# Attention: semaphores per head for scores, masks and exponentials, and the second chunk's row maxima moved from ScalarE's to SyncE's queue

## What was changed

TensorE's score products, VectorE's masks and ScalarE's exponentials now signal once for each head, and each waits for the head that it reads; the exponential and the mask are one instruction for each head, in the order in which the ring's banks are freed, where two neighbouring banks were one instruction before. A product that takes over a bank of a score waits for that head's exponential alone. An exponential of one column at ScalarE's start comes ahead of the row maxima. Of the two chunks whose maxima are stored and fetched ahead of the loop, the first stays with ScalarE, and the second goes to SyncE, which then waits for its landing before it issues the loads of the second pair of heads (it waited for the first score).

```diff
--- before.py
+++ after.py
@@ -667,12 +667,16 @@
             pair = sorted((2 * i % RING_BANKS, (2 * i + 1) % RING_BANKS))
             self.banks[product] = pair
             self.freed[product] = [user.get(b) for b in pair]
-            user.update({b: product for b in pair})
+            user.update({b: (*product, h) for h, b in enumerate(pair)})
         self.age = {product: i for i, product in enumerate(self.order)}
 
     def heads(self, product):
 
-        return sorted(range(2), key=lambda h: self.age.get(self.freed[product][h], -1))
+        return sorted(range(2), key=lambda h: self.age[self.freed[product][h][:2]] if self.freed[product][h] else -1)
+
+    def score_done(self, g, h):
+
+        return 2 * g + self.heads(("score", g)).index(h) + 1
 
     def parts(self, ring, product):
 
@@ -799,6 +803,7 @@
         split = turned[:].rearrange("p (t a h) -> p a h t", t=TT, h=2)[:, 0:2]
         rows = [st.sb(f"rows{i}", [P, TT, HD]) for i in range(2)]
         att = st.sb("att", [P, 2, CH])
+        warm = st.sb("warm", [P, 1])
         ring = st.ps("ring", [P, RING_BANKS, CH])
         rg = ScoreRing()
         outp = st.ps("outp", [P, CH])
@@ -826,6 +831,12 @@
                 eng.dma_start(rows_d[n, r, :].rearrange("(t b q) -> b t q", t=TT, q=HD), rows[n % 2][r:P:HD, :, :]
                               ).then_inc(rows_stored[n % 2], 16)
 
+        def fetch_rows(eng, n):
+            p, c = divmod(n, NCH)
+            eng.wait_ge(rows_stored[n % 2], (n // 2 + 1) * 64)
+            eng.dma_start(qs[p % 2][SROWS:SROWS + 2, :, c * CH:(c + 1) * CH].bitcast(F32),
+                          rows_d[n].rearrange("(a h) q -> a h q", h=2)).then_inc(row_in[n % 2], 16)
+
         def stored_at(n):
 
             made = step_of_unit(min(last_unit_of(n) + (MAX_LAG if last_unit_of(n) >= FIRST_LEAD else 0), NG - 1))
@@ -834,8 +845,8 @@
         def fetched_at(n):
             return min(stored_at(n) + FETCH_LAG, first_step_of(n) - FETCH_BEFORE) if stored_at(n) >= 0 else -1
 
-        def masks_until(g):
-            return sum(on_diagonal(i) for i in range(g + 1))
+        def masks_before(g):
+            return sum(on_diagonal(i) for i in range(g))
 
         def load_values(eng, p):
             eng.dma_start(vs[p % 2][:, :, HD:3 * HD], v_d[:, p * 2 * HD:(p + 1) * 2 * HD].rearrange(
@@ -863,7 +874,9 @@
 
             load_values(sp, 0)
             router.load(sp)
-            sp.wait_ge(scored, 1)
+            store_rows(sp, 1)
+            fetch_rows(sp, 1)
+            sp.wait_ge(row_in[1], 16)
             queries(1, first)
             queries(1, late)
             keys(1, whole)
@@ -881,7 +894,7 @@
                     keys(p + 1, whole)
                     load_values(sp, p + 1)
                 if g % NS == NS - QT and p + 2 < NPAIR:
-                    sp.wait_ge(scored, p * NS + NS - QT)
+                    sp.wait_ge(scored, 2 * (p * NS + NS - QT))
                     queries(p + 2, first)
             store(NPAIR - 1, NCH - 1)
 
@@ -893,7 +906,7 @@
                 if before and before[0] == "unit":
                     pe.wait_ge(unit_taken, before[1] + 1)
                 if before and before[0] == "score":
-                    pe.wait_ge(exped, before[1] + 1)
+                    pe.wait_ge(exped, rg.score_done(*before[1:]))
 
             def unit_product(v):
                 p, (t, g) = v // NS, UNITS[v % NS]
@@ -928,13 +941,13 @@
                     wait_freed(("score", g), h)
                     last = pe.matmul(out[h][:, start:CH], ks[par][:, h, kt * P:(kt + 1) * P],
                                      qs[par][:, h, c * CH + start:(c + 1) * CH], start=True, stop=True)
-                last.then_inc(scored, 1)
+                    last.then_inc(scored, 1)
 
             def sums(g):
                 p, (c, kt) = g // NS, MAIN[g % NS]
                 n = p * NCH + c
                 off, _ = main_span(c, kt)
-                pe.wait_ge(exped, g + 1)
+                pe.wait_ge(exped, 2 * g + 2)
                 if kt == 0 and n == 0:
                     pe.wait_ge(router.rank_taken, 1)
                 if kt == 0 and n:
@@ -968,33 +981,26 @@
                     act.wait_ge(stored[c % 2], n // 2 * 64)
                 act.activation(att[:, c % 2, :], outp[:], ACT.Copy).then_inc(copied, 1)
 
-            def fetch_rows(n):
-                p, c = divmod(n, NCH)
-                act.wait_ge(rows_stored[n % 2], (n // 2 + 1) * 64)
-                act.dma_start(qs[p % 2][SROWS:SROWS + 2, :, c * CH:(c + 1) * CH].bitcast(F32),
-                              rows_d[n].rearrange("(a h) q -> a h q", h=2)).then_inc(row_in[n % 2], 16)
-
-            for n in range(NN):
-                if stored_at(n) < 0:
-                    store_rows(act, n)
-                    fetch_rows(n)
+            act.activation(warm[:], ident[:, 0:1], ACT.Exp)
+            store_rows(act, 0)
+            fetch_rows(act, 0)
             for g in range(NG):
                 p, (c, kt) = g // NS, MAIN[g % NS]
                 off, _ = main_span(c, kt)
                 if kt == COPY_AT and g > COPY_AT:
                     copy_out(*divmod(p * NCH + c - 1, NCH))
-                if on_diagonal(g):
-                    act.wait_ge(masked, masks_until(g))
-                else:
-                    act.wait_ge(scored, g + 1)
                 if g >= 4:
                     act.wait_ge(summed, g - 3)
-                for hs, banks in rg.parts(ring, ("score", g)):
-                    last = act.activation(probs[:, g % 4, hs, off:CH], banks[:, :, off:CH], ACT.Exp)
-                last.then_inc(exped, 1)
+                for i, h in enumerate(rg.heads(("score", g))):
+                    if on_diagonal(g):
+                        act.wait_ge(masked, 2 * masks_before(g) + i + 1)
+                    else:
+                        act.wait_ge(scored, 2 * g + i + 1)
+                    act.activation(probs[:, g % 4, h, off:CH], ring[:, rg.banks["score", g][h], off:CH], ACT.Exp
+                                   ).then_inc(exped, 1)
                 for n in range(NN):
                     if fetched_at(n) == g:
-                        fetch_rows(n)
+                        fetch_rows(act, n)
                 piece, between = divmod(g - SPLIT_FROM, SPLIT_EVERY)
                 if g >= SPLIT_FROM and not between and piece < len(ahead):
                     ws.hi(act, piece)
@@ -1024,11 +1030,10 @@
             def mask(g):
 
                 off, _ = main_span(*MAIN[g % NS])
-                dve.wait_ge(scored, g + 1)
-                for hs, banks in rg.parts(ring, ("score", g)):
-                    block = banks[:, :, off:off + P]
-                    last = dve.tensor_tensor(block, block, over_heads(neg_k, hs), ALU.add)
-                last.then_inc(masked, 1)
+                for i, h in enumerate(rg.heads(("score", g))):
+                    block = ring[:, rg.banks["score", g][h], off:off + P]
+                    dve.wait_ge(scored, 2 * g + i + 1)
+                    dve.tensor_tensor(block, block, neg_k, ALU.add).then_inc(masked, 1)
 
             def finish_max(n, link):
 
```

## The computation

```python
q, k, v = jnp.split(xn @ Wqkv + bqkv, 3, axis=-1)          # each as 16 heads of 32
scores = jnp.einsum('bhid,bhjd->bhij', q, k) * scale
scores = scores + alibi_causal_bias(s, NUM_HEADS)          # -inf above the diagonal
attn = jax.nn.softmax(scores, axis=-1)
out = jnp.einsum('bhij,bhjd->bhid', attn, v)
return out.transpose(0, 2, 1, 3).reshape(b, s, 512) @ Wo + bo
...
x = x + attention(xn) + two_expert_ffn(xn)                 # first layer
x = x + linear_attention(xn2) + ternary_glu(xn2)           # second layer
```

## Baseline

| what | before |
|---|---|
| time, median of 3 runs | 1808.58 us (1805.0 to 1808.94) |
| the profiled execution: its own time, its span | 1813.86 us, 1812.2 us |
| TensorE (PE) busy, share of the span | 87% |
| VectorE (DVE) busy | 54% |
| ScalarE (ACT) busy | 33% |
| GpSimd (POOL) busy | 36% |
| attention, first product to last copy | 167.6 to 852.2 us |
| PE, DVE, ACT busy of 100 us, 430 to 530 us | 95.29, 74.84, 48.56 us |
| PE busy of 35 us at a granted clock of 0.56, 160 to 195 us | 17.32 us |

### Its profile

One profiled execution on the slowest core, in us unless ns is written; L12 is line 12 of the kernel. 1 busy time (PEld: TensorE's weight loads), 2 busy tenths in 40 slices (PEclk: granted clock), 3 DMA queues, 4 the chain that ended last, 5 costly groups with the idle time before them and its releaser, 6 DMA issues. The chain is left out here.

```text
span 1812.2 us, 21860 instructions
## 1 busy us (share of the span) xinstructions
PE 1584.8 (87%) x7890; PEld 1084.3 (60%) x7890; DVE 987.1 (54%) x1587; ACT 589.4 (33%) x862; POOL 648.8 (36%) x530
## 2 busy tenths in 40 slices
PE   5998769899999999997979999759999983799997
PEld 4886434444444444443657777547777762588886
DVE  7765657777877787770535555455455543122322
ACT  3210226545444445445222121153432320122221
POOL 4000033275788578591236666433020210000000
PEclk9998789999999999999889999969999996799999
DMA  6875603543545364331751212153030113610210
GB/s 227 276 235 150 112 7 100 117 97 87 133 110 115 65 158 108 65 108 42 254 168 47 70 53 71 36 190 111 1 117 30 65 48 113 218 58 36 93 46 23
DMA packets 99026, 188.48 MB, mean 104 GB/s; under 512 B 28890, under 2 KB 37994, under 8 KB 97050
## 3 DMA queue, kind: packets, MB, share of 16 engines
q1 hardware_dynamic: 76958, 120.59, 24.2%
q0 software_dynamic: 13648, 51.61, 9.7%
q10 hardware_dynamic: 8320, 14.96, 2.4%
HBM read 121.97 MB, written 65.16 MB: 103 GB/s over the span
## 5 line engine op out<-in xcount | busy, mean ns | idle before, releaser
L993 ACT ACTIVATE att_probs<-att_ring 128x1024 f32<-128x1024 f32 (+5 forms) x365 | 281.3, 807 | 333.8 <-DVE att_ring L1030 182.9
L1021 DVE TENSOR_REDUCE att_maxes<-att_ring 128x2 f32<-128x1024 f32 (+7 forms) x366 | 339.5, 948 | 82.1 <-PE att_ring L908 73.0
L943 PE MATMUL att_outp<-att_probs,att_vs 128*64 128x512 f32 (+3 forms) x1280 | 278.1, 557 | 0.5 <-ACT att_att L969 0.5
L1587 PE MATMUL glu_u<-glu_xh,glu_w 128*128 128x512 f32 x352 | 139.0, 395 | 18.8 <-DMA glu_xl<-zn_lo 18.8
L943 PEld LDWEIGHTS att_outp<-att_probs,att_vs 128*64 128x64 f32 x1280 | 79.5, 139 | 117.7 <-issue 96.0
L908 PE MATMUL att_ring<-moew_wbl,moew_wal 100*128 100x512 f32 (+2 forms) x320 | 113.0, 399 | 32.2 <-ACT att_probs L993 25.8
L1588 PE MATMUL glu_u<-glu_xl,glu_w 128*128 128x512 f32 x352 | 138.7, 394 | 0.0
L908 PE MATMUL att_ring<-route_wbh,route_wah 100*128 100x512 f32 (+2 forms) x320 | 114.5, 419 | 23.3 <-ACT att_probs L993 12.3
L1646 DVE TENSOR_TENSOR glu_hid<-glu_sig,glu_u 128x512 f32<-128x512 f32 x44 | 30.3, 688 | 169.8 <-ACT glu_sig L1626 169.8
L929 PE MATMUL att_ring<-route_wah,route_wbh 102*128 102x512 f32 (+2 forms) x320 | 104.9, 406 | 14.1 <-ACT att_probs L993 11.5
L1660 POOL DMA_DIRECT2D out<-glu_y x4 | 3.2, 789 | 312.9 <-DVE glu_y L1651 252.3
(11 more groups left out here) (273 smaller groups left out, 3331.0 us busy)
## 6 DMA issues: line engine op xcount, KB each, us to landing
att_q_raw<-in_w POOLq DMA_DIRECT2D x48, 352.0 KB, 3.9
w_ternary<-att_q_out POOLq DMA_DIRECT2D x24, 352.0 KB, 2.6
glu_w<-w_ternary ACTq DMA_DIRECT2D x9, 768.0 KB, 12.9
xn<-qkv_x SPq DMA_DIRECT2D x4, 1024.0 KB, 7.3
q_hi<-qkv_hi SPq DMA_DIRECT2D x16, 256.0 KB, 3.9
q_lo<-qkv_lo SPq DMA_DIRECT2D x16, 256.0 KB, 4.4
k_hi<-qkv_hi SPq DMA_DIRECT2D x16, 256.0 KB, 2.9
k_lo<-qkv_lo SPq DMA_DIRECT2D x16, 256.0 KB, 3.5
```

Of the source, the lines that this page charges most:

```text
L943: last = pe.matmul(outp[v_cols(h), off:CH], vs[p % 2][:, kt, v_cols(h)], probs[:, g % 4, h, off:CH], start=kt == 0, stop=kt == TT * (c + 1 ...
L993: last = act.activation(probs[:, g % 4, hs, off:CH], banks[:, :, off:CH], ACT.Exp)
L1021: last = dve.tensor_reduce(maxes[:, hs, t, g:g + 1], banks[:, :, 0:width], AX.X, ALU.max)
L1587: pe.matmul(u[:, n % 2, :], w[:, k, s], xh[par][:, k, :], start=k == 0, stop=False)
```

## A guess before measuring

Attention was taken as bound by TensorE, which stops for ring banks that aren't free. The sum 11 (start) + 2 (clock) + 24 (ring) = 37 us gave 1772 us, range 1754 to 1794.

## Timing with the edit

The kernel now needs 2.3% less time.

| what | before | after |
|---|---|---|
| time, median of 4 runs | 1808.76 us (1805.0 to 1810.3) | 1766.76 us (1764.4 to 1769.54) |
| ratio, 95% interval | | 0.9771 (0.9750 to 0.9793) |
| the profiled execution: its own time, its span | 1813.86 us, 1812.2 us | 1764.4 us, 1762.7 us |
| last chunk's copy in attention | 851.63 us | 803.76 us |
| from that copy to the end of the span | 960.6 us | 958.9 us |

The kernel became faster by 2.3%, some 42 us, and all of it lies in attention: what follows takes as long as before.

What follows compares the result with a forecast made beforehand.

Steps and rivals of the forecast that it cites:

- TensorE stops where a bank of the ring isn't free: In attention, 168 to 852 us, TensorE is nearest to full; its products run one after the other and stop there.
- The 11 us stop at the start goes: TensorE's 10.74 us wait for the first exponential goes with these maxima on SyncE and the table warmed: 11 us.
- the next pair's loads start later; I take no loss from that: At the start, the loads of the next pair of heads go out later; no loss was counted.
- The half clock after the stop shortens, some 2 us: At the start, TensorE stays busy, so its half clock after the stop should shorten: some 2 us, an estimate.
- 24 us from the ring: Unit products taking over a score's bank in attention wait less for exponentials: 24 us gained.
- the bounds of 29 and 77 us: True loss of TensorE to unit products' waits for exponentials, as weight loads overlap with products still running.
- The bank comes 0.6 us sooner: One head's exponential takes 0.60 us where both took 1.03, and starts a product earlier; about a mean stop, 86.5 / 131.
- 32 us more of ScalarE, in idle time: Split exponentials cost ScalarE 32 us more, split masks VectorE under 48 us, both in idle time mostly.
- the way to a slower kernel: Mask and exponential latency paces the loop; two dearer instructions per step lengthen it: about 1822 us; chance of slower 0.05.

Runs made afterwards that it cites:

- the start alone: The kernel before with the second chunk's maxima, then the next pair's loads, on SyncE and the table load ahead, one count for both heads: 1803.21 us, ratio 0.9974.

## Review

### Why the total was right, with the start too large and the ring too small

The main cause of the 42 us: a product that takes over a score's PSUM bank no longer waits for the exponentials of both heads. It waits for one, which starts a product earlier, so two steps of the loop take 3.59 us on the mean where they took 3.88 (over the last seven of the eight pairs of heads). With the start of the change kept but both of these undone (one signal for the two heads' scores, one wait for the two heads' exponentials), the kernel took 1807.83 us, no faster than before; with the start put back and the signals per head kept it took 1779.3 us, 1.7% faster than before.

- **"TensorE stops where a bank of the ring isn't free" was right.** Unit products' weight loads waited 86.5 us for exponentials before and 25.6 us after, and TensorE made 432 products in 100 us where it had made 410.
- **"The 11 us stop at the start goes" was right for the stop and wrong for its worth.** The exponential started at 182.8 where it had started at 194.4, and TensorE lost nothing there. But the prediction counted those 11 us to the end, with 2 more for the clock, and the start alone, put into the kernel before, made it 0.26% faster (0.07 to 0.45%), 1 to 8 us. The step that failed is "the next pair's loads start later; I take no loss from that". It asked whether the loads would be late for their own reader, and they were not. What was late was what stood behind them on SyncE: the first chunk's output took 13.25 us to issue, the third chunk's maxima, ready at 201.6, left at 213.68, and TensorE stopped 5.47 us for them.
- **"The half clock after the stop shortens, some 2 us" did not happen.** The granted clock was 0.50, which is 1.2 GHz, from 168 us on in both kernels, ahead of the stop, and it stayed there over the same work behind it: 10.0 us before (195.4 to 205.4) and 10.3 us in the changed kernel (183.6 to 193.9), where TensorE had not stopped. The stop for the third chunk's maxima then brought 0.50 back, from 218 to 224 us.
- **"24 us from the ring" was the right mechanism and too small.** The signals per head, with the start put back, gave 1.7% (1.54 to 1.86%), 28 to 34 us. That lies at the lower of the bounds of 29 and 77 us read from the waits; the sum took 24, less than the lower one, and gave no reason for it.
- **"The bank comes 0.6 us sooner" has two parts, and they don't add.** Freeing the banks by head without the earlier start kept 2.1 of the 2.3% (1773.29 us). Starting earlier without freeing by head kept 1.3% (1787.26 us). Both shorten one and the same wait, that of unit products' weight loads for exponentials: 92.9 us with neither, 67.9 with the earlier start, 33.7 with the banks freed by head, 25.6 with both. So undoing one costs less than it is worth alone.
- **"32 us more of ScalarE, in idle time" was off in size.** The exponentials took 298.4 us where they had taken 281.3, 17 us more, since two in a row overlap (1.08 us where one of both heads took 1.025). VectorE's masks took 64.2 us where they had taken 55.9, 8 more and not nearly 48. The split instructions with both waits undone cost little: that kernel, at 1807.83 us, stood 0.30% behind the one with the start alone, some 5 us and hardly clear of noise. That they would pace the loop, the way to a slower kernel, did not happen.

So the total of 37 us came close to the 42 measured because two errors went opposite ways, which is luck: 13 us counted for the start and its clock where the start alone gave some 5, and 24 for the ring where the signals per head gave some 31. The two alone make 36 of the 42 us, and the intervals leave room for the rest.

### What to carry to other kernels

Where a ring of buffers couples two engines, signal at the grain at which buffers are taken over, and do the buffer wanted first first, as this kernel does (no run tried another order): a dearer pair of instructions on a half idle engine is cheap against a stop of the full one. Moving work to another queue delays all that stands behind it there: look for the next small, urgent transfer on that queue, and not only at the reader of the one that was moved. And count instructions per stretch of time, as a busy share of 95% can hide 5% of throughput.

### What the runs showed of the hardware

- Two exponentials of 128x512 in a row took 1.08 us together, though one took 0.604 us, and one of 128x1024 took 1.025 us: the second overlaps the first, and a split costs 0.05 us and not the 0.18 of two single times.
- The Trainium skill ("ScalarE: Activation LUTs", section "What ACT_TABLE_LOAD costs") gives 186 ns and 0.833 ns for each element for an ACTIVATE with immediate scale and bias, and says that those back to back overlap by about 93 ns. The trace agrees: (1025 - 604) / 512 = 0.82 ns for each element and 604 - 421 = 183 ns besides; two in a row overlap by 2 x 604 - 1080 = 128 ns, somewhat more than stated.
- Two masks of 128x128 took 0.48 us in a row where one of 128x256 took 0.42.
- A short DMA issue can hold its engine for over 13 us behind large loads of the same queue (13.25 us for one store of 64 KB; 0.32 us in the kernel before, where no loads were issued right ahead of it). Another engine's queue issued four stores in 2.22 us in that time, but they landed only some 10 us later.
